# State recursion and steady bias as products of TensorE in an AdaLN block with a long convolution

### What does this kernel compute?

```python
h = _layernorm(x, axis=-1) * (1 + ca) + sa
# inside the attention part:
E = jnp.exp(-(tau * dt)[:, None] * t[None, :])     # 64 decays
K = mix @ E                                       # 256 channels x T
y = fft_convolution(u, K) + D * u                 # u: layernorm of h
x = x + y
g = _layernorm(x); x = x + fc2(gelu(fc1(g)))
# outside:
x = x + ga * attention(h)
x = x + gb * tanh(((h2 @ w) @ w1) @ w2 + bias)     # h2: modulated layernorm of x
```

### What does the change do?

The carried state is no longer added on VectorE: for each pair of batches TensorE adds the product of the whole group before, the decayed state of the group before, and, into the other half, the product of this group's first 64 tokens. The state is copied from PSUM by ScalarE, ym is computed straight from PSUM one step earlier, y is added two steps after entry rather than three, and products are 512 columns wide. The steady part (f_all times mixb) is accumulated in y's PSUM banks, so p_tab, its copies and its adds go. The Toeplitz ring has seven slots, loaded when the matrices are stored; three gate tiles are loaded later, in the place of used slots.

```diff
-SLOTS = 2
+SLOTS = 7
...
-        FIRST_STEPS = dict(first=2, last=G + 2, full_from=4, full_to=G - 3)
+        FIRST_STEPS = dict(first=2, last=G + 1, full_from=4, full_to=G - 3)
...
             sp.wait_ge(k_out, 16 * KB)
-            sp.wait_ge(wf_split, 1)
-            sp.wait_ge(p_done, G // B)
             for slot in range(SLOTS):
                 load_toep(slot)
...
+                if n == GATE_BANK:
+                    sp.wait_ge(conv_mm, n)
+                    for q, t in ((GA, ga_t), (GB, gb_t), (GAB2, gab2_t)):
+                        rows(q, t, gates_in)
...
-            pool.wait_ge(p_done, G // B)
-            for n in range(CONV_BANKS):
...
-                    pool.tensor_tensor(hc, hc, pc, ALU.add).then_inc(p_added, 1)
...
-            def half_states_of(k, par):
+            def states_of(k, par):
 
                 act.wait_ge(z_mm, k + 1)
-                if after(k - 2):
-                    act.wait_ge(y_mul, k - 1)
-                act.copy(st[bot, par, :, :], z_bank(par)[bot, :, :]).then_inc(st_done, 1)
+                act.copy(st[bot, par, :, :], z_bank(par)[top, :, :]).then_inc(st_done, 1)
...
             def step(t, par):
-                if live(t - 2):
-                    half_states_of(t - 2, par)
                 if live(t + 2):
                     z_of(t + 2, par)
+                if live(t - 1) and not (isinstance(t, int) and t in (1, G)):
+                    states_of(t - 1, 1 - par)
                 if live(t):
                     zh_of(t, par)
...
-            times_table(0)
-            times_table(1)
...
             def rest_of(t, par):
                 if live(t - 2):
-
-                    v.wait_ge(z_mm, t - 1)
...
-                    v.scalar_tensor_tensor(st[top, 1 - par, :, :], st[top, par, :, :], d_g[:, 0:1], z_bank(par)[top, :, :],
-                                           ALU.mult, ALU.add).then_inc(carried, 1)
-                if live(t - 3):
-                    v.wait_ge(y_mm, t - 2)
-                    v.tensor_tensor(group(h, t - 3), group(h, t - 3), by_batch(f1), ALU.add).then_inc(y_added, 1)
+                    v.wait_ge(y_mm, t - 1)
+                    v.tensor_tensor(group(h, t - 2), group(h, t - 2), by_batch(f1), ALU.add).then_inc(y_added, 1)
...
-                if live(t - 2):
-                    v.wait_ge(st_done, t - 1)
-                    if after(t - 4):
-                        v.wait_ge(y_mm, t - 3)
-                    v.tensor_tensor(ym[:, par, :, :], st[:, par, :, :], over_batches(mixw[:, :]), ALU.mult) \
+                if live(t - 1):
+                    v.wait_ge(z_mm, t)
+                    if after(t - 2) and not (isinstance(t, int) and t == G):
+                        v.wait_ge(st_done, t - 1)
+                    if after(t - 3):
+                        v.wait_ge(y_mm, t - 2)
+                    v.tensor_tensor(ym[:, 1 - par, :, :], z_bank(1 - par), over_batches(mixw[:, :]), ALU.mult) \
                         .then_inc(y_mul, 1)
...
             def states_of(k, par):
 
                 pe.wait_ge(zh_done, k + 1)
                 if after(k - 2):
+                    pe.wait_ge(y_mul, k - 1)
                     pe.wait_ge(st_done, k - 1)
-                    pe.wait_ge(carried, k - 1)
-                for b in range(B):
-                    last = mm(z_bank(par)[:, b, :], w_z[:, :], group(zh, k)[:, b, :], True, True)
+                for q in range(B // 2):
+                    bank, now = (acc, tr)[par][:, q, :], two_batches(group(zh, k), q)
+                    if k == 0:
+                        last = mm(bank, w_0[:, :], now[top, :], True, True)
+                        continue
+                    mm(bank[top, :], w_z[:, top], two_batches(group(zh, k - 1), q), True, k == 1)
+                    if k > 1:
+                        mm(bank[top, :], w_d[bot, :], two_batches(st[bot, 1 - par, :, :], q), False, True)
+                    last = mm(bank[bot, :], w_z[top, bot], now[top, :], True, True)
                 last.then_inc(z_mm, 1)
 
             def y_of(k, par):
...
-                for b in range(B):
-                    last = mm(by_batch(f1)[:, b, :], e_y[:, :], ym[:, par, b, :], True, True)
+                for q in range(B // 2):
+                    mm(f1[:, q, :], e_y[:, :], two_batches(ym[:, par, :, :], q), True, False)
+                for q in range(B // 2):
+                    last = mm(f1[:, q, :], f_all[0:HALF + 1, k, :], mixb[0:HALF + 1, :].unsqueeze(1).to_broadcast([HALF + 1, 2, C]), False, True)
                 last.then_inc(y_mm, 1)
 
             def step(t, par):
-                if live(t - 2):
-                    y_of(t - 2, par)
+                if live(t - 1):
+                    y_of(t - 1, 1 - par)
                 if live(t):
                     states_of(t, par)
 
-            pe.wait_ge(f_ready, 1)
-            for r in range(G // B):
...
-                times_table(r)
+            pe.wait_ge(k_ready, 1)
+            step(0, 0)
             step(1, 1)
-            sweep(pe, step, **dict(FIRST_STEPS, last=G))
+            for t in range(FIRST_STEPS["first"], G):
+                step(t, t % 2)
```

More of the change, by code:

```diff
@@ L66, in adaln_block @@
         h = tile(ctx, "h", [P, G, B, C])
[L67 to L70, removed]
         fb_t = tile(ctx, "fb_t", [P, C])
@@ L106, in adaln_block @@
         b2r = tile(setup, "b2r", [B, C])
-        mixb = tile(setup, "mixb", [P, C])
-        f_all = tile(setup, "f_all", [P, G, P])
         wn = tile(setup, "wn", [P, 3, KB, C])
@@ L123, in adaln_block @@
         st = tile(early, "st", [P, 2, B, C], side="right")
+        w_d = tile(early, "w_d", [P, HALF], side="right")
         ym = tile(early, "ym", [P, 2, B, C], side="right")
@@ L126, in adaln_block @@
         w_z = tile(early, "w_z", [P, P], side="right")
+        w_0 = tile(early, "w_0", [HALF, P], side="right")
         e_y = tile(early, "e_y", [P, P], side="right")
-        d_g = tile(early, "d_g", [HALF, 1], side="right")
         kpad = tile(early, "kpad", [P, KB, P - 1], side="right")
+        mixb = tile(early, "mixb", [P, C], side="right")
+        f_all = tile(early, "f_all", [P, G, P], side="right")
         early.close()
@@ L156, in adaln_block @@
         hid_lo = tile(ctx, "hid_lo", [P, HID_RING, BANK], F32R)
+        spare = tile(ctx, "spare", [P, B, C])
+        ga_t = tile(ctx, "ga_t", [P, B, C])
+        gb_t = tile(ctx, "gb_t", [P, B, C])
+        gab2_t = tile(ctx, "gab2_t", [P, B, C])
         ps = ctx.enter_context(nc.psum_tensor("ps", [P, 8, BANK], F32))
@@ L192, in adaln_block @@
         k_mm, k_step, k_ready = sem("k_mm"), sem("k_step"), sem("k_ready")
-        f_step, sums_done, f_ready, p_mm, p_done = sem("f_step"), sem("sums_done"), sem("f_ready"), sem("p_mm"), sem("p_done")
+        f_step, sums_done, f_ready = sem("f_step"), sem("sums_done"), sem("f_ready")
         ffn_tr, ffn_trd, ffn_mm, m12_done, wf_done, wf_split = (sem("ffn_tr"), sem("ffn_trd"), sem("ffn_mm"), sem("m12_done"),
@@ L204, in adaln_block @@
         z_done, za_done, h_done, zh_done = sem("z_done"), sem("za_done"), sem("h_done"), sem("zh_done")
-        z_mm, st_done, carried, y_mul, y_mm, y_added = sem("z_mm"), sem("st_done"), sem("carried"), sem("y_mul"), sem("y_mm"), sem("y_added")
-        conv_mm, conv_added, p_added = sem("conv_mm"), sem("conv_added"), sem("p_added")
+        z_mm, st_done, y_mul, y_mm, y_added = sem("z_mm"), sem("st_done"), sem("y_mul"), sem("y_mm"), sem("y_added")
+        conv_mm, conv_added = sem("conv_mm"), sem("conv_added")
         wt_tr, wt_hi, wt_lo = sem("wt_tr"), sem("wt_hi"), sem("wt_lo")
@@ L260, in adaln_block @@
         LAST_PIECE = 1
+        GATE_SLOT = 2
+        GATE_SLOTS = 3
+        GATE_BANK = (C // SLOT_CHANS - SLOTS + GATE_SLOTS) * SLOT_CHANS // BANK_CHANS
         def group(t, k):
@@ L288, in z_bank, with two_batches @@
             return by_batch((acc, tr)[par])
+        def two_batches(t, q):
+            return t[:, 2 * q:2 * q + 2, :].rearrange("p b c -> p (b c)")
         def over_batches(t):
@@ L369, in _ @@
             sp.wait_ge(mod_out, 16)
-            for q, t in ((GA, ga_t), (GB, gb_t), (GAB2, gab2_t)):
-                rows(q, t, gates_in)
             with nc.allow_non_contiguous_dma(reason="a few hundred words, once"):
@@ L475, in _ @@
             alone(pool.memset(kpad[:, :, :], 0.0))
+            alone(pool.memset(w_0[:, 0:HALF], 0.0))
             alone(pool.memset(f_all[bot, :, :], 1.0))
-            alone(pool.memset(st[top, 0, :, :], 0.0))
             alone(pool.memset(gk[:, :, :], 0.0))
@@ L495, in step @@
                     pool.wait_ge(ve_both, t + 3)
+                    if isinstance(t, int) and t == G - 1:
+                        pool.wait_ge(zh_done, t - 1)
                     pool.tensor_tensor(rstd[:, par, kinds(t), :], ve[:, kinds(t), :], mhalf[:, kinds(t), :], ALU.pow) \
@@ L601, in step @@
             def step(t, par):
-                if live(t - 2):
-                    half_states_of(t - 2, par)
```

(56 more changed lines are left out.)

### What does the profiler show before the change?

How to read it: one execution, slowest core, us unless ns; L and a number is a source line. 1 busy time by engine, 2 the same in 40 slices (tenths; PEclk the granted TensorE clock), 3 DMA queues, 4 the chain that set the end, 5 groups by cost and what they waited for, 6 DMA issues and landing times.

```text
span 704.6 us, 11825 instructions
## 1 busy us (share of the span) xinstructions
PE 609.7 (87%) x4331; PEld 539.6 (77%) x4331; DVE 538.8 (76%) x753; ACT 335.2 (48%) x618; POOL 304.3 (43%) x185
## 2 busy tenths in 40 slices
PE   4575666568799579999999999999999999999983
PEld 0463544457688569899999899899899899999973
DVE  3578999996343356888888888878878878888864
ACT  0756665662010133635644645646546546456324
POOL 3557888870555511242432432532532433423333
PEclk9557888999899779999999999999999999999995
DMA  7639930000674400010201201201102201202101
GB/s 227 177 95 253 255 85 0 0 0 18 164 181 121 121 0 1 1 47 15 61 29 31 60 3 56 60 0 60 60 0 60 60 0 60 60 1 60 45 16 60
DMA packets 58166, 45.80 MB, mean 65 GB/s; under 512 B 24205, under 2 KB 55570, under 8 KB 58138
## 3 DMA queue, kind: packets, MB, share of 16 engines
q1 hardware_dynamic: 56778, 45.41, 23.2%
q10 hardware_dynamic: 1360, 0.01, 0.1%
HBM read 32.79 MB, written 12.61 MB: 64 GB/s over the span
## 4 chain that ended last, share of the span: by engine, by line
PE 68%; POOL 9%; DVE 9%; DMA 6%; issue 4%; ACT 2%; SPq 1%; DVEq 0%; POOLq 0%; ACTq 0%
PE ps L1003 37%; PE ps L1150 26%; PE ps L1128 4%; POOL z L488 4%; POOL h L502 3%; DMA toep<-toep_d 3%; POOL rstd L496 2%; DVE ps L726 1%; DVE ym L769 1%; DMA h<-in_L_attn_x_dram 1%; DVE bn L726 1%; DMA mod_d<-modr 1%; DVE nmr L763 1%; DMA sa_t<-mod_d 1%; DVE h L759 1%
## 5 line engine op out<-in xcount | busy, mean ns | idle before, releaser
L656 ACT ACTIVATE gel<-ps,fc1b_c 128x512 f32<-128x512 f32 x128 | 87.7, 685 | 191.8 <-PE ps L1003 145.6
L1150 PE MATMUL ps<-fc_hi,hid_hi 128*128 128x256 f32 x512 | 144.5, 282 | 0.1
L1150 PE MATMUL ps<-fc_hi,hid_lo 128*128 128x256 f32 x512 | 143.1, 280 | 0.0
L1150 PE MATMUL ps<-fc_lo,hid_hi 128*128 128x256 f32 x512 | 143.0, 279 | 0.0
L895 DVE TENSOR_TENSOR hid_lo<-gel,hid_hi 128x512 fp32r<-128x512 f32 x128 | 116.3, 908 | 4.4
L530 POOL TENSOR_TENSOR xr<-s,xr 128x1024 f32<-128x1024 f32 (+1 forms) x17 | 38.7, 2275 | 183.5 <-DVE s L947 183.5
L1003 PE MATMUL ps<-g_hi,fc_hi 128*128 128x512 f32 x256 | 103.5, 404 | 3.5 <-DVE g_lo L895 3.5
L1003 PE MATMUL ps<-g_hi,fc_lo 128*128 128x512 f32 x256 | 101.9, 398 | 0.0
L1003 PE MATMUL ps<-g_lo,fc_hi 128*128 128x512 f32 x256 | 101.8, 398 | 0.0
L1150 PEld LDWEIGHTS ps<-fc_hi,hid_hi 128*128 128x128 f32 x512 | 96.1, 188 | 4.1 <-DVE hid_lo L895 0.6
L1150 PEld LDWEIGHTS ps<-fc_lo,hid_hi 128*128 128x128 f32 x512 | 96.1, 188 | 3.8
(11 more groups left out here) (133 smaller groups left out, 1208.8 us busy)
## 6 DMA issues: line engine op xcount, KB each, us to landing
h<-in_L_attn_x_dram SPq DMA_DIRECT2D x16, 512.0 KB, 5.5
toep<-toep_d SPq DMA_DIRECT2D x32, 256.0 KB, 4.1
xr<-in_L_attn_x_dram SPq DMA_DIRECT2D x16, 512.0 KB, 4.6
out_dram<-tb SPq DMA_DIRECT2D x15, 512.0 KB, 3.2
toep_d<-kpad SPq DMA_DIRECT2D x2, 2048.0 KB, 12.3
w_raw<-in_L_attn_fc_w_dram SPq DMA_DIRECT2D x8, 256.0 KB, 4.1
wm<-in_L_wmod_dram SPq DMA_DIRECT2D x1, 1024.0 KB, 7.7
wm<-in_L_wmod_dram SPq DMA_DIRECT2D x1, 512.0 KB, 4.1
```

Of the source, the lines that this page charges most:

```text
L656: act.activation(gel[:, m % 2, :], f1[:, m % 2, :], ACT.Gelu, bias=fc1b_c[:, m:m + 1]).then_inc(gelu_done, 1)
L1150: last = pe.matmul(by_batch(acc)[:, b, :], g[:, ring, b * P:(b + 1) * P], w[:, m, :], start=m == 0 and n == 0 and b % 2 == 0, stop=m == MB ...
```

### How fast was the old version?

| | us |
|---|---|
| median of 3 runs | 707.66 (707.29 to 708.73) |
| the profiled execution, time | 706.33 |
| the profiled execution, span | 704.6 |
| PE busy | 609.7 (87%) |
| PE weight loads busy | 539.6 (77%) |
| DVE busy | 538.8 (76%) |
| ACT busy | 335.2 (48%) |
| POOL busy | 304.3 (43%) |

### Did it help?

New time over old: 1.0418, so slower.

The changed kernel takes 735.2 us (median of 4 runs, 734.18 to 742.69; a fifth execution on record took 738.56) against 707.47 us for the kernel before beside it: 27.7 us more, a ratio of 1.0418, 95% interval 1.0357 to 1.0478. The profiled execution is the longest of the four, 742.69 us with a span of 741.0 us.

A forecast was written before the change was run, and what follows sets the result against it. It took TensorE's products, in series with state copy and ym, to bound the first pass at about 11.5 us a group. 52 - 8 + 2 + 2 = +48 us gave 755 us, 8 times in 10 between 737 and 775.

The forecast's parts named there:

- The wait, forecast 2.5 us: First pass: states, state copy, ym, y and the next states stand in series; with semaphores that wait is about 2.5 us.
- Five units of products: First pass, TensorE: three states products and two for y instead of two units, at 1.75 us each, 8.8 us per group.
- this overlap: TensorE overlaps products using different array halves; first pass stays at 7.76 us, kernel near 697 us; chance of faster 0.05.
- The pace, forecast 11.5 us: First pass: one group costs about 11.5 us instead of 7.76, adding 52 us over groups 2 to 15.
- the share set aside for the lower clock: First pass: the 11.5 us per group includes a few products at the lower clock.
- The pace before, read off GpSimd: First pass of the kernel before: one group per 7.76 us, from GpSimd's h rows, with slack on TensorE.
- The start, forecast +2 us: Prologue loses table products and copies, about 2 us; wide products of groups 0 and 1 take about 4 more.
- The last y, forecast +2 us: The last y costs 2 us more.
- The convolution, forecast -8 us: Convolution: only TensorE's idle on Toeplitz loads, 7.9 us, is given back; other refills already run under products.

### Why was the prediction right, and what it had wrong?

The forecast was 755 us, 8 times in 10 between 737 and 775, slower because TensorE gets more products and because they stand in one chain with the state copy and ym. The direction and the chain came true. The size did not: 735.2 us lies 1.8 us below that range, +27.7 us where +48 was forecast. The pace became slower by the second reason alone. **The main cause is the wait in series: in the first pass TensorE stands 2.40 us of each 10.14 us group while ScalarE copies the state and VectorE makes ym.** With all products kept and only the order changed so that copy and ym run under y, a group took 7.66 us and the kernel 707.4 us, 0.9978 of the kernel before (0.9962 to 0.9994), against 1.0418 for the change as made.

*The wait, forecast 2.5 us.* Measured 2.40: copy 1.00, ym 1.22, the rest semaphores. Copy and ym read the same two banks of PSUM, where TensorE's products land: the copy half of the partitions, ym all of them. The Trainium skill, "PSUM — Partial Sum Buffer", section "PSUM bank collisions raise a hardware error", has it that two engines must not access the same bank and 32-partition quadrant at once. No run here tried it; the traces only show the two one after the other. Reading one bank with ym while the other is copied was not tried either.

*Five units of products, forecast 8.8 us and "already more than 7.76".* This is the step that failed. They took 7.74 us, no more than a group had taken before. A unit took 1.82 us, near the 1.75 of the forecast, but the decayed-state product and the first-half product, 64 x 64 each on disjoint rows and columns of the array, start 0.01 us apart and run together, so the states' three units took 4.11 us. With the same products reordered so that no neighbours are disjoint, states took 5.94 us. The Trainium skill, "TensorEngine Tiling (Array Packing)", section "Key Properties", says that different tiles can execute in parallel; this trace agrees, by these 1.83 us. The forecast named this overlap, but only as the way to a kernel that isn't slower; it came without that result, because the wait stayed.

*The pace, forecast 11.5 us, +52 us over 14 groups.* Measured 10.14, or +33.6. Of the 1.36 us that were too much, the units make 1.1, the wait 0.1 and the share set aside for the lower clock 0.2. That share, 2.8 us over 14 groups, was needed, but in another place: ten later groups ran at a granted clock of 1.00, and two early ones lost 4.0 us.

*The pace before, read off GpSimd.* 7.76 us was right, but VectorE was as full: it was busy 46.00 of 46.50 us between 85 and 131.5 us. The change frees it (48.60 of 101.37 us), and that buys nothing, since TensorE alone needs 7.7 us a group now.

*The start, forecast +2 us.* It cost more: states of group 1 ended 10.6 us later in the profiled execution, behind y of group 0 and at the lower clock (0.52 from 50 to 75 us). Hiding the wait doesn't mend it: there the convolution still began 8.5 us later than in the kernel before. Where the clock rises differs between executions: with only the ring cut back, which leaves the instructions of this pass as they are, states of group 1 ended at 62.6 us instead of 66.35 and later groups lost more, so that y of group 14 began at 204.65 us against 204.56. The profiled execution was 7.5 us above the median (742.69 against 735.2); where that lies no trace tells.

*The last y, forecast +2 us.* Measured -3.7 between the states of the last group and the convolution, because the kernel before still made another y there.

*The convolution, forecast -8 us.* Measured -7.6, with TensorE's 8.1 us of idle before these products gone. With the ring cut back to two slots in the changed kernel the idle on loads was 14.6 us and the kernel took 755.95 us, so the seven slots are what gives it.

Between the profiled executions these terms make 37.6 (the 14 groups with the two slow ones) + 10.6 - 3.7 - 7.6 - 0.5 = +36.4 us, where the forecast had 52 + 2 + 2 - 8 = +48. The groups were forecast 14.4 us too dear and the start 8.6 us too cheap, so it is in part luck that the total came as near as it did.

*What could not be added up.* With the steady part left out (1.8 us a group) the kernel took 730.08 us and a group still 10.24 us, 0.1 more than with it. A cycle of 9.1 us through statistics, GpSimd, z and the copy behind it then holds the copy back in every second group, the wait grows to 3.09 us, and the y products after it run at half rate (3.78 us instead of 1.98, at a granted clock of 0.50). Counting a product's time as a saving assumes that the clock and the order of the other engines stay as they are.

### What carries over to other kernels?

When work moves onto the busiest engine, count first what then stands in series with it: here equal products took 735.2 or 707.4 us, by whether copy and multiply ran between two of them or under another. Place an independent product (the y of the group before) between a product and the one that needs its result. Price two small products on disjoint rows and columns of the array as one only if they are neighbours in issue order (here 4.11 against 5.94 us for the states of a group).

### What did the runs show of the hardware?

- A wait of 2.42 us left TensorE at the full clock in the later groups of the changed kernel (y products in 1.98 us, granted clock 1.00 over ten groups), but in two of its early groups the y products after the same wait took 3.78 and 3.40 us. With the ring cut back, eleven such groups ran at 1.00 and then, after the same 2.42 us, the y products took 3.43 us at a granted clock of 0.57. A wait of 2.41 us in the kernel with reordered states was followed by slower products in the groups shown (y in 3.31 us, granted clock 0.87 to 0.88), and one of 3.09 us, without the steady part, by half-rate ones (3.78 us). So the length of the wait alone doesn't tell the clock.
- In these traces VectorE's ym over 128x1024 was slow only where it read SBUF and GpSimd worked beside it. In the kernel before it reads SBUF, and took 2.48 to 2.78 us between 84 and 155 us, in the groups where GpSimd's h add (h<-z,sa_t) ran beside it; the first two rows below show one such group. Near the end of the pass, with GpSimd idle since 157.88 us (the next two rows), it took 1.21 us:

```profile
151.93 2.35 POOL L502 TENSOR_TENSOR h<-z,sa_t 128x1024 f32<-128x1024 f32 x1
152.58 2.78 DVE L769 TENSOR_TENSOR ym<-st,mixw 128x1024 f32<-128x1024 f32 x1
...
156.86 1.02 POOL L496 TENSOR_TENSOR rstd<-ve,mhalf 128x4 f32<-128x4 f32 x1 [2.58 <-DVE ve L721]
...
159.14 1.21 DVE L769 TENSOR_TENSOR ym<-st,mixw 128x1024 f32<-128x1024 f32 x1
```

In the changed kernel it reads PSUM, and took 1.22 us (at 112.05) while GpSimd multiplied z beside it (110.71 to 113.06).
